# Summing the scanned states by accumulating DMAs to DRAM instead of on VectorE and TensorE

## What was changed

ScalarE scales all four tiles of each state into one of three SBUF buffers `terms`, reading from two PSUM banks instead of one. For each state GpSimd issues one DMA of the buffer (1 MB) to one of two sums in DRAM (`y_rows`), adding to what is there; the first state of a unit is written instead of added, and the skip term `u * D` is written to the other sum. After each issue GpSimd writes one element and waits for that write. An addition to a sum waits until the one before it on that sum has landed, and a buffer is filled again when its transfer has landed. At the end of a unit both sums are loaded back (`y_back`), and the transposing matmuls before the gate add the two. The multiply-and-adds on VectorE, the identity matmuls of tile 0 and the final addition of their bank go. The gate's tanh goes straight into `fused`, all four gate pieces of a unit stand ahead of its four transposes, and the feed-forward's tanh goes into `hm2`. The scheduler is given the new steps and makes the order of all engines anew.

```diff
-KEPT = (0,)
-MIX_BANK, TURNED, DECAY_BANKS = 5, (2,), (6, 7)
-NDEC, NST, NB = len(DECAY_BANKS), 3, 3
+MIX_BANK, TURNED, DECAY_BANKS = 5, (2, 4), (6, 7)
+NDEC, NST, NB, NTERM = len(DECAY_BANKS), 3, 3, 3
+TERMS, SUMS = NS + 1, 2
+sum_of, sum_no = lambda m: (m + 1) % SUMS, lambda m: m // SUMS + 1
+term_of = lambda m: m // NS * TERMS + 1 + m % NS
...
-        y = sb("y", [P, 2, UK, DI])
+        terms = sb("terms", [P, NTERM, UK, DI])
+        even = sb("even", [P, 1])
...
+        y_rows = nc.dram_tensor("y_rows", (NU, SUMS, P, UK * DI), F32, kind="Internal").ap()
...
+        y_back = [conv_in[:, :, 0:UT], conv[:, :, :]]
...
+        def landed(term):
+            u, n = divmod(term, TERMS)
+            m = NS * u + n - 1
+            return (S[f"added_{sum_of(m)}"], 16 * sum_no(m)) if n else (S["skipped"], 16 * (u + 1))
...
+                def skip_out(u):
+                    sp.wait_ge(*freed("skip", u, ND - 1))
+                    sp.dma_start(y_rows[u, 0], flat(terms[:, TERMS * u % NTERM])).then_inc(S["skipped"], 16)
+                def y_in(u):
+                    sp.wait_ge(S["delta_done"], delta_no(min(u + 1, NU - 1)))
+                    for s in range(SUMS):
+                        sp.wait_ge(S[f"added_{s}"], 16 * NS // SUMS * (u + 1))
+                        sp.dma_start(y_back[s], y_rows[u, s].rearrange("p (k d) -> p k d", d=DI)).then_inc(S["y_in"], 16)
...
+                def add_up(m):
+                    u, n = divmod(m, NS)
+                    to, done = y_rows[u, sum_of(m)], S[f"added_{sum_of(m)}"]
+                    g.wait_ge(S["term_done"], UK * (m + 1))
+                    if sum_no(m) > 1:
+                        g.wait_ge(done, 16 * (sum_no(m) - 1))
+                    if n == 0:
+                        g.dma_start(to, flat(terms[:, term_of(m) % NTERM])).then_inc(done, 16)
+                    else:
+                        if n == 1:
+                            g.wait_ge(S["skipped"], 16 * (u + 1))
+                        g.dma_start(to, flat(terms[:, term_of(m) % NTERM]), accum_op=ALU.add).then_inc(done, 16)
+                    G.memset(even[:, :], 0.0).then_inc(S["pool_even"], 1)
+                    g.wait_ge(S["pool_even"], m + 1)
...
+                    if d == 0 and u:
+                        a.wait_ge(*landed(TERMS * u - NTERM))
+                    A.activation(terms[:, TERMS * u % NTERM, :, d * P:(d + 1) * P],
+                                 mix_bank("skip", u, d).rearrange("p (k d) -> p k d", d=P), ACT.Copy).then_inc(S["bank_free"], 1)
...
-                def accumulate(m, k):
+                def term(m, k):
                     u, n = divmod(m, NS)
-                    if k in KEPT:
-                        a.wait_ge(S["hT_ps"], UK * m + k + 1)
+                    a.wait_ge(S["hT_ps"], UK * m + k + 1)
+                    if k == 0:
                         if n == 0:
                             a.wait_ge(*freed("turn_c", u))
-                        if m:
-                            a.wait_ge(S["kept_sum"], m)
-                        A.activation(kept[:, :], bank(TURNED[k % len(TURNED)]), ACT.Copy, scale=csb[:, u % 2, k, NS + n:NS + n + 1])\
-                            .then_inc(S["kept_read"], 1)
+                        if term_of(m) >= NTERM:
+                            a.wait_ge(*landed(term_of(m) - NTERM))
+                    A.activation(terms[:, term_of(m) % NTERM, k, :], bank(TURNED[k % len(TURNED)]), ACT.Copy,
+                                 scale=csb[:, u % 2, k, NS + n:NS + n + 1]).then_inc(S["term_done"], 1)
...
-                def keep(m, k):
-                    u, n = divmod(m, NS)
-                    t.wait_ge(S["kept_read"], m + 1)
-                    if n == 0 and u:
-                        t.wait_ge(S["kept_out"], u)
-                    T.matmul(kept_bank, ident[:, :], kept[:, :], start=(n == 0), stop=(n == NS - 1))\
-                        .then_inc(S["kept_sum"], 1)
...
-                        t.wait_ge(S["y_acc"], len(BY_VECTOR) * NS * (u + 1))
-                        t.wait_ge(S["kept_out"], u + 1)
+                        t.wait_ge(S["y_in"], 16 * SUMS * (u + 1))
                     for k in range(UK):
-                        last = T.transpose(mix_bank("turn_y", u, d)[:, k * P:(k + 1) * P], y[:, u % 2, k, d * P:(d + 1) * P], ident[:, :])
+                        for s in range(SUMS):
+                            last = T.matmul(mix_bank("turn_y", u, d)[:, k * P:(k + 1) * P], y_back[s][:, k, d * P:(d + 1) * P],
+                                            ident[:, :], start=(s == 0), stop=(s == SUMS - 1), is_transpose=True)
                     last.then_inc(S["bank_full"], 1)
...
-                def accumulate(m, k):
-                    if k in KEPT:
-                        return
-                    u, n = divmod(m, NS)
-                    v.wait_ge(S["hT_ps"], UK * m + k + 1)
-                    if n == 0:
-                        v.wait_ge(*freed("skip", u, ND - 1))
-                    else:
-                        v.wait_ge(*sums(m - 1, k))
-                    V.scalar_tensor_tensor(y[:, u % 2, k, :], bank(TURNED[k % len(TURNED)]), csb[:, u % 2, k, NS + n:NS + n + 1],
-                                           y[:, u % 2, k, :], ALU.mult, ALU.add).then_inc(S["y_acc"], 1)
-                def keep_out(u):
-                    v.wait_ge(S["kept_sum"], NS * (u + 1))
-                    for k in KEPT:
-                        V.tensor_tensor(y[:, u % 2, k, :], y[:, u % 2, k, :], kept_bank, ALU.add)\
-                            .then_inc(S["kept_out"], 1)
```

More of the change, by code:

```diff
@@ L81, in run @@
         return at
+PATIENCE_NS, ROUNDS = 40, 18
 HOP_NS = {("ACT", "ACT"): 50, ("ACT", "DVE"): 142, ("ACT", "PE"): 270, ("ACT", "POOL"): 218, ("ACT", "SP"): 145,
@@ L95 @@
 BY_SCALAR = [(which, u) for which, u in GROUPS if u > 0 and which != FFN2 or u + 1 < NU and which == FFN2]
-BY_VECTOR = [k for k in range(UK) if k not in KEPT]
 CHUNK = FF // 2
@@ L128, in step @@
         key = (engine, name, *args)
-        if engine == "POOL" and name != "load" or engine == "DVE" and (name in PORT_STEPS or PORT_PARTS.intersection(args)):
+        if engine == "POOL" and name not in ("load", "add_up") or engine == "DVE" and (name in PORT_STEPS or PORT_PARTS.intersection(args)):
             on_port.add(key)
@@ L219, in schedule @@
             if up:
-                step("ACT", 393, "tanh_g", i, c, after=[("PE", "gate_up", i, piece - 1), ("DVE", "h_step", i - 1, "silu", c)])
-                h_step("DVE", 435, "silu", ("ACT", "tanh_g", i, c), h("subtract", i - 2), chunk=c)
+                step("ACT", 393, "tanh_g", i, c, after=[("PE", "gate_up", i, piece - 1), h("subtract", i - 2)])
+                h_step("DVE", 435, "silu", ("ACT", "tanh_g", i, c), chunk=c)
                 h_step("DVE", 435, "up", ("DVE", "h_step", i, "silu", c), ("PE", "gate_up", i, piece), chunk=c)
@@ L245, in schedule, with use @@
     uses, last_on, last_use = {}, {}, [None, ("ACT", "weight", "down", 0, "place")]
-    def use(name, *args, parts, readers, bank=MIX_BANK):
+    def use(name, *args, parts, readers, bank=MIX_BANK, also=()):
         free_no, free = last_on.get(bank, (0, ("ACT", "weight", "down", 0, "place")))
@@ L256, in use @@
             same = engine == readers[-1][0] == last_use[1][0]
-            step(engine, ns, name, *args, after=[before], follows=last_use[1:] * same)
+            step(engine, ns, name, *args, after=[before, *also], follows=last_use[1:] * same)
             before = (engine, name, *args)
@@ L291, in mixer_start @@
             fetch(m + n)
[L292 removed]
+        use("turn_c", u, parts=[(150, [("ACT", "project_x", u), ("ACT", "term", NS * (u - 1) - 1, UK - 1)])],
             readers=[("ACT", 160)], bank=next_bank())
         for d in range(ND):
[L295 removed]
+            use("project_dt", u, d, parts=[(856, [("ACT", "project_x", u), ("ACT", "term", NS * (u - 1) - 1, UK - 1)])],
                 readers=[("ACT", 1190)], bank=next_bank())
@@ L321, in mixer_start @@
         for d in range(ND):
-            use("skip", u, d, parts=[(940, [])], readers=[("ACT", 480)], bank=next_bank())
+            use("skip", u, d, parts=[(940, [])], readers=[("ACT", 527)], bank=next_bank(), also=[("POOL", "add_up", NS * u - NTERM)])
+        step("SP", 100, "skip_out", u, after=[("ACT", "skip", u, ND - 1)], lag=4000)
     sp = lambda u, k: ("DVE" if u == 0 or k == 0 else "POOL", "softplus", u, k)
@@ L327, in mixer_end @@
     def mixer_end(u):
+        step("SP", 100, "y_in", u, after=[("POOL", "add_up", NS * (u + 1) - 1)] + [sp(u + 1, 1)] * (u + 1 < NU), lag=9000)
         def gate(d):
-            use("project_z", u, d, parts=[(1712, [sp(u, 1)] * (u + 1 == NU))], readers=[("ACT", 500), ("DVE", 600)])
+            use("project_z", u, d, parts=[(1712, [])], readers=[("ACT", 500), ("DVE", 600)],
+                also=[("POOL", "keep_resid", min(u + 1, NU - 1)), ("ACT", "turn_in", min(u + 1, NU - 1), KD - 1)] +
```

(41 more changed lines are left out.)

43 lines of the change are left out of this document (14 added, 29 removed).

## The computation

```python
x = x + 0.5 * ffn(layernorm(x), w_gate, w_up, w_down)          # FP4-rounded inputs and weights
x = x + mamba(layernorm(x), ...)
x = x + 0.5 * ffn(layernorm(x), w_gate, w_up, w_down)
# in mamba, 512 channels (d) and 16 states (n):
def step(h, inp):
    u_t, d_t, B_t, C_t = inp
    dA = jnp.exp(d_t[:, :, None] * A[None])
    h = dA * h + (d_t * u_t)[:, :, None] * B_t[:, None, :]
    y = jnp.einsum('bdn,bn->bd', h, C_t)
    return (h, y)
# ys + u * D, times silu(gate), times w_out, plus residual
```

## Baseline

| | |
|---|---|
| time, median of 3 (lowest to highest) | 894.76 us (892.61 to 895.17) |
| profiled execution: its time, span of its slowest core | 894.26 us, 892.5 us |
| spans of the eight cores | 888.2 to 892.5 us |
| granted TensorE clock, mean | 0.898 to 0.904 |
| busy, core of 892.5 us | VectorE 801.4, TensorE 705.6, ScalarE 491.3, GpSimd 486.4 us |
| DMA | 25.65 MB, mean 29 GB/s |

### Profiler output for the unedited kernel

How to read it: one execution, slowest core, us unless ns; L and a number is a source line. 1 busy time by engine, 2 the same in 40 slices (tenths; PEclk the granted TensorE clock), 3 DMA queues, 4 the chain that set the end, 5 groups by cost and what they waited for, 6 DMA issues and landing times.

```text
span 892.5 us, 9728 instructions; the slowest of 8 cores (888.2 to 892.5 us)
## 1 busy us (share of the span) xinstructions
PE 705.6 (79%) x2900; PEld 439.9 (49%) x2900; DVE 801.4 (90%) x1051; ACT 491.3 (55%) x1018; POOL 486.4 (54%) x357
## 2 busy tenths in 40 slices
PE   0679998686679678886787797789598969889896
PEld 0356646444246455653355464436355645556664
DVE  6798878899999999998999999998999999999873
ACT  3736565873485455584586449657455445553331
POOL 2624313855367865585558956454985656560311
PEclk9999989798779789997999698898679988999998
DMA  8100010100000100000100110110001100100000
GB/s 260 10 0 2 0 38 0 48 24 25 25 24 12 37 24 24 25 25 24 38 24 12 36 36 25 30 26 24 30 25 41 30 25 30 36 7 7 12 13 19
DMA packets 20389, 25.65 MB, mean 29 GB/s; under 512 B 5536, under 2 KB 11552, under 8 KB 20336
## 3 DMA queue, kind: packets, MB, share of 16 engines
q1 hardware_dynamic: 20336, 25.02, 9.6%
HBM read 22.79 MB, written 2.23 MB: 28 GB/s over the span
## 4 chain that ended last, share of the span: by engine, by line
PE 33%; DVE 32%; issue 17%; ACT 12%; POOL 4%; DMA 1%; DVEq 0%; POOLq 0%; SPq 0%; ACTq 0%
DVE state L1419 11%; PE ps L1259 10%; PE ps L1286 6%; DVE y L1442 6%; PE ps L1195 6%; DVE conv L1365 3%; ACT ps L1018 2%; PE ps L1173 2%; PE ps L1205 2%; PE ps L1232 2%; POOL state L822 1%; ACT summed L915 1%; PE ps L1149 1%; PE ps L1271 1%; ACT kept L1040 1%
## 5 line engine op out<-in xcount | busy, mean ns | idle before, releaser
L822 POOL TENSOR_TENSOR state<-du,b_sb 128x1024 f32<-128x1024 f32 x128 | 306.1, 2413 | 175.4 <-PE ps L1195 163.8
L1419 DVE TENSOR_TENSOR_SCAN state<-ps,state 128x1024 f32<-128x1024 f32 x128 | 291.8, 2280 | 7.8 <-ACT ps L1018 7.4
L1195 PE MATMUL ps<-ident,state 128*128 128x128 f32 x1024 | 185.8, 311 | 99.2 <-DVE y L1442 74.6
L1195 PEld LDWEIGHTS ps<-ident,state 128*128 128x128 f32 x1024 | 132.8, 157 | 208.9 <-DVE y L1442 129.1
L1018 ACT ACTIVATE ps<-delta,a_neg 128x511 f32<-128x511 f32 x256 | 167.0, 682 | 119.4 <-DVE state L1419 117.9
L1259 PE MATMUL ps<-wgu,xqT 128*128 128x352 f32 x512 | 181.2, 482 | 12.3 <-ACT xqT L1055 6.6
L1442 DVE SCALAR_TENSOR_TENSOR y<-ps,csb,y 128x512 f32<-128x512 f32 x192 | 141.5, 737 | 22.8 <-PE ps L1195 22.3
L1259 PEld LDWEIGHTS ps<-wgu,xqT 128*128 128x128 f32 x512 | 93.9, 199 | 65.2 <-issue 27.5
L1286 PE MATMUL ps<-wd,hqT 128*128 128x256 f32 (+1 forms) x384 | 105.8, 412 | 6.9 <-ACT hqT L1093 6.8
L855 POOL TENSOR_TENSOR hq<-hq,h_scale 128x704 f32<-128x704 f32 x32 | 48.3, 1511 | 99.3 <-DVE hq L595 99.3
L1286 PEld LDWEIGHTS ps<-wd,hqT 128*128 128x128 f32 (+1 forms) x384 | 72.2, 201 | 36.3 <-issue 14.0
(11 more groups left out here) (149 smaller groups left out, 1007.7 us busy)
## 6 DMA issues: line engine op xcount, KB each, us to landing
b_sb<-b_rows SPq DMA_DIRECT2D x64, 256.0 KB, 3.1
tokens<-in_L_attn_x SPq DMA_DIRECT2D x4, 512.0 KB, 9.9
out<-tokens SPq DMA_DIRECT2D x16, 128.0 KB, 1.7
win<-in_L_attn_w_in SPq DMA_DIRECT2D x1, 1024.0 KB, 10.7
y<-in_L_ffn_w_down SPq DMA_DIRECT2D x1, 704.0 KB, 8.6
delta<-in_L_ffn_w_gate SPq DMA_DIRECT2D x1, 512.0 KB, 5.4
du<-in_L_ffn_w_up SPq DMA_DIRECT2D x1, 512.0 KB, 8.9
wout<-in_L_attn_w_out SPq DMA_DIRECT2D x1, 512.0 KB, 10.3
```

The costliest lines, as they stand in the source:

```text
L822: ins = G.tensor_tensor(state[:, m % NST, of, :], du[:, u % 2, of, :], b_sb[:, m % NB, :].unsqueeze(1).to_broadcast([P, ND // 2, UT]), ALU ...
L1195: last = T.transpose(bank(TURNED[k % len(TURNED)])[:, d * P:(d + 1) * P], state[:, m % NST, d, k * P:(k + 1) * P], ident[:, :])
L1419: V.tensor_tensor_scan(flat(state[:, m % NST, of, :]), flat(decay[:, at:at + ND // 2, :]), flat(state[:, m % NST, of, :]), 0.0, ALU.mult, ...
```

## Timing with the edit

The kernel now needs 1.4% more time.

| | before | after |
|---|---|---|
| time | 894.57 us | 907.5 us (894.57 x 1.0145) |
| ratio, 95% interval | | 1.0145 (1.0122 to 1.0169) |
| profiled execution, span of its slowest core | 892.5 us | 903.3 us |
| spans of the eight cores | 888.2 to 892.5 us | 877.4 to 903.3 us |
| granted clock, mean of a core | 0.898 to 0.904 | 0.853 to 0.877 |

The changed kernel is 1.45% slower.

The account below looks back on a forecast made before the run. VectorE was taken to set the pace in the middle. Relieved of 141.5 us, four engines would stand level, 100 us becoming about 87; over 730 us that saves 95 to 105 of 894.57 us, giving 793 us, range 748 to 850.

Parts of the forecast that it names:

- VectorE gives up its 141.5 us, and they lie on the path: State tiles: all 192 multiply-and-adds leave VectorE, 141.5 us that lie on the path, with the other engines close behind.
- VectorE, 95% busy in the middle, sets the pace: From 600 to 700 us VectorE is busy 94.53 us, against TensorE 82.15, GpSimd 69.45 and ScalarE 55.44.
- At 85 to 88% busy, the 730 us of scanning shrink by 95 to 105: While states are scanned, four engines stand level at 71 to 80 us; each 100 us become about 87, saving 95 to 105.
- The transfers keep up: Adding DMA transfers of states take 10 to 15 us; with two sums, one may come every 5 to 8, needed every 11 to 12.
- The rival for a slower time: Additions from eight cores take about 26 us each, 64 states need 832 us, the kernel 930; slower was given 0.12.
- ScalarE takes over 192 tiles for 131 us: Scaling of state tiles: ScalarE did 64 of 256 at 684 ns each; doing all adds 131 us.

## Review

### Why the prediction was wrong

The measured outcome is 1.45% slower, 907.5 us by the ratio, where 793 us was forecast. The main cause is that VectorE's remaining operations on SBUF, the core's on-chip memory, began to collide with GpSimd's drives, far more than before. The test: with the drives replaced by constant writes, which read nothing from SBUF, the changed kernel took 857.9 us (ratio 0.9585), 50 us less, and the durations of VectorE's operations fell by 58 us (781 to 723). The same edit in the kernel before took 13 us from those durations (866 to 853) and moved its time by 3 us between medians, 11 between lowest executions. It was the reading more than GpSimd's load: a drive cut to a quarter left GpSimd busy 354 us against 479 with the constant one (554 in the changed kernel), and that kernel was slower, 874.3 us (the kernel before with the same quarter drive: 898.5, no gain). That the 75 us which the constant drive saved GpSimd are a part of the 50 us is not excluded. Without those 50 us the change would have been a gain of about 37 us, or 25 to 34 beside the kernel before with the same constant drive. That still leaves 65 us to the forecast; they belong to the second step below.

**VectorE gives up its 141.5 us, and they lie on the path.** The instructions went; the time did not. The durations of all VectorE's operations, added up over the groups of the profile, fell from 866 to 781 us, by 85. The multiply-and-adds and the closing additions took 144 us away, and 59 us came back in operations that had not changed: the convolution's taps 35.1 to 62.8, the rounding steps of the feed-forward (128x704) 88.9 to 98.4 and (128x256) 48.0 to 53.5, their scales 17.7 to 27.9, the activation of u 11.1 to 17.4. On all eight cores the taps took 1248 to 1383 ns. With the constant drive the sum is 723, nearly all of the 144 gone. This is the step that failed: it took the work that stays on VectorE at its old lengths. That VectorE, 95% busy in the middle, sets the pace was also less true than it looked: with a small drive the kernel before had 15 us less in VectorE's operations (866 to 851) and was not faster (898.5 us).

The Trainium skill, page "SBUF — State Buffer", section "Summary: rules for kernel authors", says that when VectorE has two SBUF inputs while a GpSimd operation reads SBUF, the second to issue is blocked until the first is done. The trace agrees: taps (two SBUF inputs) took 1316 ns beside drives that read and 784 beside drives that only write. Two products of VectorE waited longer than that sentence says, through a whole row of drives; there the measurement decides (last section).

**At 85 to 88% busy, the 730 us of scanning shrink by 95 to 105.** This step failed too. VectorE came to 86.5 us from 200 to 300 us, but from 600 to 700 no engine was busy for more than GpSimd's 72.7: the engines waited for one another. The sum was also too low by its own terms. It divided VectorE's 75 us by the share, though it put GpSimd at 79 to 84 us with its issues; from these the same share gives 90 to 99 us in place of 87, a saving of 9 to 75. The scans' own time, from the first to the last of each unit, did shrink by 85 us with the constant drive (629.8 to 544.4), close to the forecast; with the real drive by 36. But the forecast had two more terms at zero. The pauses between units rose from 23 to 50 us. The largest, ahead of the third unit, rose from 12 to 33: that unit's first scan hangs on a chain through ScalarE, VectorE and 13.4 us of GpSimd, and it starts at 493.9 us after the change and at 493.5 before, though the last scan ahead of it began 21 us earlier (460.8 against 481.9). With the constant drive it starts at 472.6, but the pause is 39 us. And the time after the last scan rose from 86 to 109 us: the first turn of the sums (the transposing matmul ahead of the gate) ran 31 us after the last scan's start, against 13. The sums were back on the chip 5 us before that turn, and without any additions the turn also came 31 us after, so what held it was TensorE's order, with feed-forward matmuls ahead of the turns. With the constant drive the pauses and the end still lost 52 us. In the profiled changed kernel: 36 saved, 27 and 23 lost, 3 gained at the start, 11 us longer.

**The transfers keep up.** Right in the length: an addition landed in 11.4 us, where 10 to 15 were assumed, and its issue took 0.87 us of GpSimd with 0.36 for the write behind it, inside the 1 to 2 us of the estimate. They still cost something, which the sum left out: with additions of 64 KB the changed kernel took 900.4 us (about 8 us less), and additions alone, put into the kernel before, cost it 17 us. The rival for a slower time, additions of 26 us each and 930 us, did not happen; the kernel became slower in another way.

**ScalarE takes over 192 tiles for 131 us.** The length was right, 681 ns each; the scalings were busy 165 us in all against 43.8, 122 more (neighbours overlap a little). Scans now wait 59 us for decays, but cutting 76 us out of the scalings shortened the kernel by 6 us only, so ScalarE's load alone is not what turned the result. The scans became 17 us shorter in that run, and the pause ahead of the third unit took 11 of them back, with a VectorE product held 9.8 us behind GpSimd's drives. With all three costs cut (drive, additions, scalings) the kernel took 842 us: the costs hide behind one another, and what this order had to give without them was 52 us, half of the forecast.

Not shown is why the new order lets the drives and the taps meet. The scheduler keeps both apart in its plan, in both kernels, and the old order held that on the chip even with additions on top (taps 745 ns). That the new plan slipped because its written durations were too short (613 ns for a scaling that took 681) is a guess, and a weak one: the kernel before has them as short (570 ns for a scaling that took 684, 663 for a multiply-and-add that took 737) and kept the taps clear. An order made anew with measured durations was not tried. Nor was it measured what TensorE's lower granted clock costs (0.853 to 0.877, against 0.898 to 0.904 before); it does not explain the 50 us, for with the constant drive it was still 0.864 to 0.888.

### What to carry to other kernels

Before an engine's relief is booked as time, ask for each operation that stays on it what it shares with its neighbours: operations that read one input from PSUM kept their length whatever GpSimd did (the removed multiply-and-adds 737 to 738 ns, the scans 2280 to 2286), and those with two inputs in SBUF did not. Compare the mean length of unchanged instructions in the two profiles first; a tap of 1316 ns instead of 745 says more than any busy share. And write down the chain that starts each stage and the one that ends it: scans quicker by 50 us left the pause ahead of the third unit (33 us, then 39) and the time after the last scan (109 us, then 108) no shorter.

### What the runs showed of the hardware

- A VectorE operation that has to wait for GpSimd can wait for a whole row of its operations, not for one. Without the additions, a 128x704 product that usually takes 0.89 us took 10.01, and ended 0.75 us after a row of six drives (481.97 us plus 14.18, against 486.89 plus 10.01). With the small scalings it took 9.78 and ended 0.74 us after such a row. It is not always so: in the changed kernel it began 1.1 us into a row of six and took 2.02 us.
- Constant writes on GpSimd let two-operand VectorE operations through (taps 784 ns), but once a small scale lasted as long as one: a scale step of 128x44, 185 ns at the median, began with a constant write of 0.95 us at 317.29 us and took 0.99. The other long scales of that run (2.34, 3.24 and 4.51 us) ended with GpSimd operations that read.
- Taking 60 issues of 0.87 us away from GpSimd did not help (905.9 us by the ratio, against 907.5): the durations of VectorE's operations grew from 781 to 801 us, with the product above among them.
